# Layer 1's biases taken through the folded query-key weights, and the per-image weights made by a GpSimd scaling and a transpose

## What was changed

- `fold` makes the product of the folded weights in both orientations, each with a 129th column that holds a bias taken through the weights of the other side: two products of 128x129 instead of one of 128x128. ScalarE evicts both at once into `folds`.
- `bias` multiplies `gn_b` with the two orientations of the fold instead of the two weights. VectorE adds the 129th columns, writes the key column of `wv_n` at once, and makes `products`.
- GpSimd makes `const_terms` and the query bias `fb` in the slot of the first `Me`.
- `bias2` has one product (the sum of `const_terms` over the partitions) instead of three, and VectorE reads it with one operation instead of three.
- `Me`: GpSimd scales the fold by `gn_a` into `fold_a` where it scaled the identity into `diag`, and TensorE transposes `fold_a` where it multiplied the fold with `diag`.

```diff
@@ gpsimd
+                if n in terms_at:
+                    pair = terms_at[n]
+                    pool.wait_ge(products_ready, pair + 1)
+                    nc.gpsimd.tensor_tensor(const_terms[:], biases_qk[:].broadcast_to([P, PAIR]), products[:],
+                                            ALU.subtract).then_inc(bias_ready, 1)
+                    nc.gpsimd.tensor_tensor(fb[:], nf[:], gn_a[:], ALU.mult).then_inc(bias_a_ready, 1)
...
+                            pool.wait_ge(*freed(("fold", 1, 0)))
                             pool.wait_ge(*freed(("wvp", 1, 0)))
-                        nc.gpsimd.tensor_scalar(diag[e][:], ident[:], gn_a[:, e:e + 1], None, ALU.mult
+                        nc.gpsimd.tensor_scalar(fold_a[e][:], folds[:, 0, :P], gn_a[:, e:e + 1], None, ALU.mult
                                                 ).then_inc(w_ready, 1)
@@ scalar
                 elif kind == "fold":
-                    nc.scalar.activation(foldT[:], tiles[:, 0, :], ACT.Copy, scale=-1.0).then_inc(freed(use)[0], 1)
+                    nc.scalar.activation(folds[:], row[:, :2 * (P + 1)].rearrange("p (a b) -> p a b", a=2), ACT.Copy,
+                                         scale=-1.0).then_inc(freed(use)[0], 1)
...
                     if l:
-                        act.wait_ge(*freed(("bias2", b // PAIR, 0)))
+                        act.wait_ge(bias_a_ready, b // PAIR + 1)
@@ vector
                     nc.vector.tensor_scalar(c_all[:, s * TILES + rows.start:s * TILES + rows.stop], part[:, :, P],
-                                            shift[:, j:j + 1], None, ALU.add).then_inc(c_ready, 1)
+                                            -1.0, shift[:, j:j + 1], ALU.mult, ALU.add).then_inc(c_ready, 1)
...
-                    nc.vector.tensor_scalar(qb[:], shifts[0], bqs[:], None, ALU.add).then_inc(bias_step, 1)
-                    nc.vector.tensor_scalar(kb[:], shifts[1], b_in[1][:, WK[1]:WK[1] + 1], None, ALU.add
+                    nc.vector.tensor_scalar(nf[:], shifts[0], folds[:, 0, P:P + 1], None, ALU.add
                                             ).then_inc(bias_step, 1)
+                    nc.vector.scalar_tensor_tensor(wv_n[:, :, P], shifts[1], folds[:, 1, P:P + 1], gn_a[:],
+                                                   ALU.add, ALU.mult).then_inc(bias_step, 1)
                     nc.vector.tensor_scalar(vb[s][:], shifts[2], bvp[1][:], None, ALU.add).then_inc(freed(use)[0], 1)
                     dve.wait_ge(bias_step, 2 * (s + 1))
-                    nc.vector.tensor_tensor(qk[:], qb[:], kb[:], ALU.mult).then_inc(bias_ready, 1)
+                    nc.vector.scalar_tensor_tensor(products[:], nf[:], folds[:, 1, P:P + 1], gn_b[:], ALU.add,
+                                                   ALU.mult).then_inc(products_ready, 1)
                 elif kind == "bias2":
                     dve.wait_ge(aux_ready, u + 1)
-                    nc.vector.scalar_tensor_tensor(fb[:], row[:, :PAIR], -1.0, gn_a[:], ALU.mult, ALU.mult
-                                                   ).then_inc(fb_ready, 1)
-                    nc.vector.tensor_tensor(wv_n[:, :, P], row[:, PAIR:2 * PAIR], gn_a[:], ALU.mult
-                                            ).then_inc(fb_ready, 1)
-                    nc.vector.tensor_copy(shift[:], row[:, 2 * PAIR:3 * PAIR]).then_inc(freed(use)[0], 1)
+                    nc.vector.tensor_copy(shift[:], row[:, :PAIR]).then_inc(freed(use)[0], 1)
@@ tensor
                 elif kind == "fold":
                     pe.wait_ge(*freed(("wT", 1, 0)))
-                    last = nc.tensor.matmul(tiles[:, 0, :], wqkT[1][:, 1, :], wqkT[1][:, 0, :], start=True, stop=True)
+                    pe.wait_ge(bqs_ready, 1)
+                    for i in range(2):
+                        last = nc.tensor.matmul(row[:, i * (P + 1):(i + 1) * (P + 1)], wqkT[1][:, 1 - i, :P],
+                                                wqkT[1][:, i, :P + 1], start=True, stop=True)
                 elif kind == "Me":
-                    pe.wait_ge(*freed(("fold", 1, 0)))
                     pe.wait_ge(w_ready, 2 * (PAIR * s + c) + 1)
-                    last = nc.tensor.matmul(tiles[:, 0, :], foldT[:], diag[c][:], start=True, stop=True)
+                    last = nc.tensor.transpose(tiles[:, 0, :], fold_a[c][:], ident[:])
                 elif kind == "bias2":
                     pe.wait_ge(ones_ready, 1)
                     pe.wait_ge(bias_ready, s + 1)
-                    for i, (w, v) in enumerate(((wqkT[1][:, 1, :], qb), (wqkT[1][:, 0, :], kb), (ones[:], qk))):
-                        last = nc.tensor.matmul(row[:, PAIR * i:PAIR * (i + 1)], w, v[:], start=True, stop=True)
+                    last = nc.tensor.matmul(row[:, :PAIR], ones[:], const_terms[:], start=True, stop=True)
                 elif kind == "bias":
-                    pe.wait_ge(wqs_ready, 1)
+                    pe.wait_ge(*freed(("fold", 1, 0)))
...
-                    for i, w in enumerate((wqs[:], w_in[1][:, WK[1], :], wvp[:])):
+                    for i, w in enumerate((folds[:, 1, :P], folds[:, 0, :P], wvp[:])):
                         last = nc.tensor.matmul(row[:, PAIR * i:PAIR * (i + 1)], w, gn_b[:], start=True, stop=True)
```

More of the change, by code:

```diff
@@ L113, in two_layers_of_attention @@
     weights_at = {}
+    terms_at = {}
     dots_at = {}
@@ L137, in two_layers_of_attention @@
             put(fold_at - 1, 0, "bias", pair, 0)
+            terms_at[fold_at] = pair
             put(fold_at, 0, "Me", pair, 0)
@@ L193, in two_layers_of_attention @@
         wqs = sb("wqs", [P, P])
-        bqs = sb("bqs", [P, 1])
         wvT = sb("wvT", [P, P])
-        wqkT = [sb(f"wqkT{l}", [P, 2, P]) for l in range(LAYERS)]
-        foldT = sb("foldT", [P, P])
-        diag = [sb(f"diag{i}", [P, P]) for i in range(PAIR)]
+        wqkT = [sb(f"wqkT{l}", [P, 2, P + 2]) for l in range(LAYERS)]
+        folds = sb("folds", [P, 2, P + 1])
+        fold_a = [sb(f"fold_a{i}", [P, P]) for i in range(PAIR)]
         m_hi, m_lo = ([sb(f"{name}{i}", [P, P], F32R) for i in range(1 + PAIR)] for name in ("m_hi", "m_lo"))
@@ L206, in two_layers_of_attention @@
         wv_n = sb("wv_n", [P, PAIR, V_STEP])
-        qb, kb, qk, fb, shift = (sb(name, [P, PAIR]) for name in ("qb", "kb", "qk", "fb", "shift"))
+        biases_qk = sb("biases_qk", [P, 1])
+        nf, products, const_terms, fb, shift = (sb(name, [P, PAIR]) for name in ("nf", "products", "const_terms", "fb",
+                                                                                 "shift"))
         vb = [sb(f"vb{i}", [P, PAIR]) for i in range(B // PAIR)]
@@ L291, in two_layers_of_attention @@
         bqs_ready = sem("bqs_ready")
+        biases_qk_ready = sem("biases_qk_ready")
+        products_ready = sem("products_ready")
+        bias_a_ready = sem("bias_a_ready")
         scores_ready = sem("scores_ready")
@@ L394, in _ @@
             sp.dma_start(w_in[1][:, 3, :], w_out).then_inc(layer1_in, 16)
-            for i in range(3):
-                sp.dma_start(b_in[1][:, i:i + 1], column(b_qkv[i * C:(i + 1) * C])).then_inc(layer1_in, 16)
+            for i, to in enumerate((b_in[1][:, 0:1], b_in[1][:, 1:2], wqkT[1][:, 1, P:P + 1])):
+                sp.dma_start(to, column(b_qkv[i * C:(i + 1) * C])).then_inc(layer1_in, 16)
             sp.dma_start(b_in[1][:, 3:4], column(b_out)).then_inc(layer1_in, 16)
@@ L576, in evacuate @@
                 elif kind == "wT":
-                    nc.scalar.activation(wqkT[s][:], tiles[:, 0:2, :], ACT.Copy).then_inc(freed(use)[0], 1)
+                    nc.scalar.activation(wqkT[s][:, :, :P], tiles[:, 0:2, :], ACT.Copy).then_inc(freed(use)[0], 1)
                 elif kind == "u":
@@ L657, in read_aux @@
                     dve.wait_ge(aux_ready, u + 1)
-                    nc.vector.tensor_copy(wqkT[0][:], tiles[:, 0:2, :]).then_inc(freed(use)[0], 1)
+                    nc.vector.tensor_copy(wqkT[0][:, :, :P], tiles[:, 0:2, :]).then_inc(freed(use)[0], 1)
                 elif kind == "M":
@@ L778, in _ @@
                                             ).then_inc(wqs_ready, 1)
-                    nc.vector.tensor_scalar(bqs[:], b_in[1][:, WQ[1]:WQ[1] + 1], scale_in[:], None, ALU.mult
-                                            ).then_inc(bqs_ready, 1)
+                    nc.vector.tensor_scalar(wqkT[1][:, 0, P:P + 1], b_in[1][:, WQ[1]:WQ[1] + 1], scale_in[:], None,
+                                            ALU.mult).then_inc(bqs_ready, 1)
                     dve.wait_ge(bqs_ready, 1)
+                    nc.vector.tensor_tensor(biases_qk[:], wqkT[1][:, 0, P:P + 1], wqkT[1][:, 1, P:P + 1], ALU.mult
+                                            ).then_inc(biases_qk_ready, 1)
                 measured = group_at.get(n - 1, FIRST_GROUPS)
@@ L877, in make_aux @@
                     pe.wait_ge(*freed(("wT", 0, 0)))
-                    last = nc.tensor.matmul(tiles[:, 0, :], wqkT[0][:, 0, :], wqkT[0][:, 1, :], start=True, stop=True)
```

(5 more changed lines are left out.)

## The computation

```python
# layer 0
q = x @ wq + bq;  k = x @ wk + bk;  v = x @ wv + bv
attn = softmax(q @ k.T * C ** -0.5)
x = (attn @ v) @ wp + bp + x
# layer 1
h = group_norm(x, groups=32, eps=1e-3) * gamma + beta     # per image: h = x * a + b, a and b per channel
q, v, k = split(h @ w_qkv + b_qkv)
x = (softmax(scale * q @ k.T) @ v) @ w_out + b_out + x
```

## Where the time went without the edit

| what | value |
|---|---|
| time, median of 3 runs | 283.85 us |
| the profiled execution's own time | 284.58 us |
| its span in the trace | 282.8 us |
| TensorE busy (PE) | 278.5 us, 98% |
| VectorE busy (DVE) | 229.4 us, 81% |
| ScalarE busy (ACT) | 178.1 us, 63% |
| GpSimd busy (POOL) | 82.8 us, 29% |

### Its profile

The page is one execution under the profiler, slowest core; times in us unless marked ns, Lnnn a source line. Parts: engine busy times, 40 slices in busy tenths (PEclk is TensorE's granted clock), DMA queues, the critical chain, the costliest instruction groups (busy, mean ns, idle before and its releaser), DMA issues.

```text
span 282.8 us, 4532 instructions
## 1 busy us (share of the span) xinstructions
PE 278.5 (98%) x1585; PEld 237.9 (84%) x1585; DVE 229.4 (81%) x425; ACT 178.1 (63%) x331; POOL 82.8 (29%) x127
## 2 busy tenths in 40 slices
PE   8999999999999999999999999999999999999995
PEld 7888888888888888887888888888888888888894
DVE  1899878798788998988887898869688687869962
ACT  2698666756766765675666847466576657566641
POOL 1888406705365056701102015410100101010000
PEclk9999999999999999999999999999999999999999
DMA  6211231110010100101010010120201121012312
GB/s 169 54 39 26 52 36 41 37 39 0 1 37 3 37 4 9 29 2 37 0 39 0 0 38 3 36 41 12 64 2 37 37 37 41 0 37 40 53 33 65
DMA packets 12613, 8.97 MB, mean 32 GB/s; under 512 B 2672, under 2 KB 11632, under 8 KB 12592
## 3 DMA queue, kind: packets, MB, share of 16 engines
q0 software_dynamic: 1680, 3.96, 6.8%
q1 hardware_dynamic: 10480, 4.66, 6.5%
q10 hardware_dynamic: 432, 0.07, 0.1%
HBM read 6.56 MB, written 2.13 MB: 31 GB/s over the span
## 4 chain that ended last, share of the span: by engine, by line
PE 98%; ACT 0%; issue 0%; DVE 0%
PE scores L967 32%; PE y L1010 30%; PE pT L985 20%; PE aux L930 4%; PE aux L914 3%; PE aux L909 2%; PE aux L846 1%; PE scores L935 1%; PE scores L1010 1%; PE aux L840 1%; PE pT L840 1%; PE aux L896 0%; PE aux L902 0%; PE aux L891 0%; PE aux L875 0%; ACT o_tok L566 0%
## 5 line engine op out<-in xcount | busy, mean ns | idle before, releaser
L792 DVE TENSOR_SCALAR_CACHE_REDUCE nscores<-scores,c_all 128x1024 f32<-128x1024 f32 x64 | 82.0, 1281 | 23.6 <-PE scores L967 22.6
L620 ACT ACTIVATE pT_hi<-pT 128x512 fp32r<-128x512 f32 x128 | 69.3, 595 | 26.2 <-PE pT L985 25.3
L806 DVE TENSOR_TENSOR pT_lo<-pT,pT_hi 128x512 fp32r<-128x512 f32 x128 | 82.0, 682 | 2.9 <-ACT pT_hi L620 2.7
L626 ACT ACTIVATE probs<-nscores,neg_max 128x1024 f32<-128x1024 f32 x64 | 74.0, 1156 | 1.6 <-DVE nscores L792 1.4
L985 PE MATMUL pT<-ident,probs 128*128 128x128 f32 x512 | 66.8, 273 | 0.0
L985 PEld LDWEIGHTS pT<-ident,probs 128*128 128x128 f32 x512 | 59.0, 142 | 5.2 <-issue 0.6
L1010 PE MATMUL y<-pT_hi,v_hi 128*128 128x512 f32 (+1 forms) x128 | 54.6, 427 | 0.0
L967 PE MATMUL scores<-r_hi,q_hi 128*128 128x512 f32 x128 | 51.8, 405 | 0.0
L967 PE MATMUL scores<-r_lo,q_hi 128*128 128x512 f32 x128 | 50.7, 396 | 0.0
L967 PE MATMUL scores<-r_hi,q_lo 128*128 128x512 f32 x128 | 50.3, 394 | 0.0
L1010 PE MATMUL y<-pT_lo,v_hi 128*128 128x512 f32 (+1 forms) x128 | 49.5, 387 | 0.0
(11 more groups left out here) (166 smaller groups left out, 295.6 us busy)
## 6 DMA issues: line engine op xcount, KB each, us to landing
inv_all<-inv_rows POOLq DMA_DIRECT2D x15, 256.0 KB, 4.5
x_in<-in_x_dram SPq DMA_DIRECT2D x8, 256.0 KB, 3.8
out_dram<-o_tok SPq DMA_DIRECT2D x7, 256.0 KB, 2.4
out_dram<-o_tok SPq DMA_DIRECT2D x2, 128.0 KB, 1.8
inv_rows<-inv_sum POOLq DMA_DIRECT2D x15, 2.0 KB, 8.8
w_in<-in_L_conv_w_qkv_dram SPq DMA_DIRECT2D x1, 192.0 KB, 3.3
w_in<-in_L_conv_wq_dram ACTq DMA_DIRECT2D x1, 64.0 KB, 3.0
w_in<-in_L_conv_wk_dram SPq DMA_DIRECT2D x1, 64.0 KB, 3.1
```

The source lines that it names most:

```text
L620: nc.scalar.activation(pT_hi[g % 2][:, PER * half:PER * (half + 1), P * q:P * (q + 1)], pT[half][:], ACT.Copy).then_inc(pT_hi_ready[half], 1)
L626: nc.scalar.activation(probs[n % PBUFS][:], nscores[n % 2][:], ACT.Exp, scale=-1.0, bias=neg_max[:, n:n + 1], accum_out=row_sum[:, n:n + 1 ...
L792: nc.vector.tensor_scalar(nscores[n % 2][:], scores[n % 2][:], c_all[:, n:n + 1], None, ALU.subtract, ALU.min, accum_out=neg_max[:, n:n + ...
L806: nc.vector.tensor_tensor(pT_lo[g % 2][:, rows, cols], pT[half][:], pT_hi[g % 2][:, rows, cols].bitcast(F32), ALU.subtract).then_inc(pT_lo ...
```

## A guess before measuring

The prediction took TensorE to bound the kernel everywhere. Its terms, -0.74 (`bias2`), -0.44 (`Me`) and +0.33 us (fold), summed to -0.85 to -0.9 us, giving 282.95 us, 0.3% less, range 282.4 to 283.6 us.

## Timing with the edit

The edit hardly moved the run time (-0.43%).

The changed kernel takes 282.89 us, median of six runs (282.68 to 283.35), the kernel before in the same rounds 283.94 us (283.75 to 284.44). The ratio is 0.9957 with a 95% interval of 0.9946 to 0.9967: faster by 0.43%, or 1.2 us by the ratio and 1.05 us by the medians.

The account below looks back on a forecast made before the run.

Parts of the forecast that it names:

- TensorE bounds, and passes count one for one: Whole kernel: TensorE is busy 98% of the span, so passes taken or given show in the end one for one.
- Three products to one: In `bias2`, three products of two columns become one: 0.59 us falls to 0.22 us, in two pairs, -0.74 us.
- `Me` as a transpose: In `Me`, a two-pass product of 0.22 us becomes a one-pass transpose of 0.11 us, four times: -0.44 us.
- The fold: At the fold, four passes of 129 columns, 0.14 us each, replace two: 0.55 instead of 0.22 us, +0.33 us once.
- Off the chain: Four tiny VectorE operations removed, ScalarE's wider fold eviction and GpSimd's scaling are off the chain; no size given.
- The other side: At `bias2` in both pairs, late GpSimd constant terms stall TensorE about 1 us each: 285.0 us; chance of slower 0.05.

## Afterwards

### Why the prediction was right in its time, and where its terms missed

**The main cause is shown.** The kernel became faster by 1.05 to 1.2 us (282.89 against 283.94 us, ratio 0.9957 [0.9946, 0.9967]) because TensorE, which is busy 98% of the span and by the profile waits for another engine only at the start (1.1 us) and at the end (0.5 us), got fewer passes. With TensorE's passes put back as they were (the second orientation of the fold not computed) and every other engine left as changed, the kernel took 284.21 us against 284.27 before (ratio 0.9992 [0.9982, 1.0002]). From the first transposes to the last it took 259.54 us there, 259.63 and 259.56 in two traces of the kernel before, and 258.44 in the changed one.

**TensorE bounds, and passes count one for one.** This was the prediction's ground, and it held. The slots of the two traces move against each other by 0.1 us or more just where the change touches TensorE: +0.22 us at the fold, -0.44 at the four `Me` together, -0.90 at the two `bias2`, together -1.12 us.

**Three products to one: -0.74 us was forecast, -0.90 came.** The step that was mis-sized took one product of two columns for as dear as one of 128 columns, 0.22 us. Alone between the scores and the transposes it takes 0.13 to 0.14 us to the next start, where three took 0.58 to 0.59. With the two others put back alone the two slots grew by 0.44 and 0.45 us and the kernel took 283.81 us (0.9983 of the kernel before, where the changed one has 0.9957). What counts is being the first behind the scores, not being alone. The kernel before already had it, its first product taking 0.14 us from 190.28 to the start of the second, and the others 0.22 to 0.23 us each:

```profile
190.42 0.36 PE L896 MATMUL aux<-kb,wqkT 128*128 128x2 f32 x2
190.65 0.36 PE L896 MATMUL aux<-qk,ones 128*128 128x2 f32 x2
```

Pass by pass the same trace has starts at 190.28, 190.31, 190.42, 190.53 and 190.65: only the first two lie 0.03 us apart, the others 0.11 to 0.12. The first pass's weights began to load at 190.06, under the last product of the scores; the next loads begin at 190.28, 190.39, 190.50 and 190.62, each 0.03 us ahead of its pass. By these rows the passes follow their loads, and the first load is hidden under the scores; no run changed the loads alone, so this reading is not shown.

The Trainium skill, on the page "TensorE: Matmul & The Clock Gate" in "Back-to-back issue gap", says that in a stream of weight loads and products both set the spacing. The traces agree as far as they go: two passes of two columns, each with its own weights, take as long between starts as two of 128, 0.22 us, when they stand behind another such product. That products with hardly a column still cost a tenth of a microsecond a pass is what made the removed ones worth removing.

**`Me` as a transpose: -0.44 us was forecast, -0.44 came.** A product of float32 operands is two instructions, a transpose one; between starts it went from 0.22 to 0.11 us, four times. With the transposes made as products again and nothing else, the four slots gave back 0.44 us. The time of that kernel (283.01 us, ratio 0.9961 [0.9947, 0.9976]) is too coarse to show it.

**The fold: +0.33 us was forecast, +0.22 came.** The mis-sized step is 0.14 us for a pass of 129 columns. It was read off the chain of waits, where six such passes have 0.83 us. In the timeline of the kernel before those six take 0.69 us, from their start to that of the scores behind them, or 0.115 each:

```profile
131.86 0.94 PE L914 MATMUL aux<-wv_n,r 128*128 128x129 f32 x6
132.55 0.47 PE L967 MATMUL scores<-r_hi,q_hi 128*128 128x512 f32 x1
```

The fold's four passes take 0.44 us (53.02 to 53.46), 0.11 each, so the 129th column costs nothing that these rows show. The row of the chain runs to the end of the last pass (132.80), when the scores have been running since 132.55. Both misses went the same way (0.16 and 0.11 us), which is why the forecast fall of 0.9 us came out at 1.05 to 1.2 us, and why the prediction stood on the edge of 0.3% where the runs are beyond it; its range, 282.4 to 283.6 us, was wide enough for both misses.

**Off the chain: held.** The prediction had VectorE's four operations, ScalarE's wider eviction and GpSimd's scaling cost or bring nothing. With TensorE's passes put back and these left as changed, the stretch from the first transposes to the last was within 0.1 us of the kernel before (259.54 against 259.63 and 259.56 us). By the times they and the start together bring 0.2 us (ratio 0.9992), with an interval from none to 0.5 us. VectorE has three operations less, not four (422 against 425): four went, and one that multiplies the two biases came in ahead of the pairs.

**The other side: did not come.** The strongest way to a slower kernel was GpSimd being late with the constant terms, so that TensorE stalls at `bias2`. GpSimd ends them at 185.83 us in the second pair, and TensorE begins the product at 189.34, right behind the scores; in the first pair it is 118.80 and 123.61.

**Open.** The first transposes come 0.31 us earlier in the changed kernel's trace. Traces of kernels with the same start lie up to 0.75 us apart there, so no part of the gain is put down to it. Nor is it ruled out: the stretch behind the first transposes fell by 1.1 to 1.2 us, which is the gain of the medians, but the interval of the ratio (0.94 to 1.53 us) leaves room for 0.3 us more.

### What to carry to other kernels

Where one engine is busy all the time and waits for nothing, count its instructions: here passes taken away came out at the end even where they had an output of two columns, and work could go to engines with slack, as its result was there 3.5 us or more before it was asked for. Size a pass by the distance between starts in the timeline, in a place like the one where it will stand (first behind other work, or behind another small product), and not by its own duration or by a group's share of the chain. A step of 0.1 us that the times can't resolve is seen by laying a mark that every slot has side by side in two traces.

### What the runs showed that was not expected

A tiny VectorE operation took five to nine times its usual time while GpSimd worked. VectorE's product of 128x2 that hands over to GpSimd, in the first pair of the changed kernel (the two engines' timelines; GpSimd first):

```profile
117.19 1.31 POOL L466 TENSOR_TENSOR r_lo<-r,r_hi 128x512 fp32r<-128x512 f32 x1
118.60 0.20 POOL L475 TENSOR_TENSOR const_terms<-biases_qk,products 128x2 f32<-128x2 f32 x1
```

```profile
117.37 1.15 DVE L730 SCALAR_TENSOR_TENSOR products<-nf,folds,gn_b 128x2 f32<-128x2 f32 x1
```

It takes 1.15 us, until 118.52, and GpSimd's subtraction ends at 118.50; in the second pair, with GpSimd idle, it takes 0.21 us. The kernel before has the same: 1.29 us for its product of the two biases beside the same subtraction, 0.15 us without it. The Trainium skill, page "SBUF — State Buffer", section "Terms", has one read and write port pair of SBUF for which the two engines arbitrate: one holds it for its whole instruction, and the other is blocked. The rows agree, since the product ends just as the subtraction does; no run took the subtraction away. It cost nothing here, as TensorE needs what comes of it 5 us later (123.61).
